# First cross-attention: weighing by three single-pass products, exponentials by head, late division

### What is the reference?

```python
qh = (q @ Wq).reshape(b, l, 16, 64).transpose(0, 2, 1, 3)
kh = (kv @ Wk).reshape(b, s, 16, 64).transpose(0, 2, 1, 3)
vh = (kv @ Wv).reshape(b, s, 16, 64).transpose(0, 2, 1, 3)
qh, kh = rms_norm(qh, q_norm_w), rms_norm(kh, k_norm_w)
scores = einsum('bhld,bhsd->bhls', qh, kh) / sqrt(64)
attn = softmax(where(mask, scores, -1e9), axis=-1)
o = einsum('bhls,bhsd->bhld', attn, vh)
return o.transpose(0, 2, 1, 3).reshape(b, l, 16 * 64) @ Wo
```

### Which lines change?

- The context tokens (now one buffer) and the exponentials are each split into a high part (fp32r) and the rest; the weighing becomes high x high, low x high and high x low, six fp32r matmuls of 400 columns in place of two fp32 ones.
- VectorE's scaling of the scores goes. ScalarE reads the scores' banks itself, one activation for each head (100 columns), with the key's inverse norm as scale and the mask as bias. The banks come free when the exponentials are done.
- High weights are copied by ScalarE in even steps and VectorE in odd ones; VectorE subtracts for the low weights. ScalarE copies the high tokens, GpSimd subtracts for the low ones, in three groups a batch.
- The sums over tokens come out as one column a head (queries on the partitions); VectorE inverts 8 columns. The output product is kept apart by head (two units of four heads) and divided as it is added to x, by one VectorE instruction a head.

```diff
+            def load(b):
+                if not (isinstance(b, int) and b == 0):
+                    sp.wait_ge(s_tok_low, 3 * b)
...
+                for a in range(4):
+                    h = 4 * (i % 2) + a
+                    t = pe.matmul(qb[0:L, 0, a * D:(a + 1) * D], oraw[:, h * L:(h + 1) * L], wvo[:, 8 * half + h, :],
+                                  start=True, stop=True)
...
             def slot(b, i):
-                    pe.wait_ge(s_free, ITEMS * b + i - 1)
+                elif last >= 0:
+                    pe.wait_ge(s_exp, NS * b + step_of[last] + 1)
...
-                for a in range(2):
-                    t = pe.matmul(ring[:, r + a, 0:4 * L], k["ones"][0:SP_MAX, :],
-                                  acc[half][:, a * 4 * L:(a + 1) * 4 * L], start=True, stop=True)
+                for h in range(8):
+                    t = pe.matmul(ring[0:L, r, h:h + 1], acc[half][:, h * L:(h + 1) * L],
+                                  k["ones"][0:SP_MAX, 0:1], start=True, stop=True)
...
             def weigh(b, u, s):
-                pe.wait_ge(s_exp, NS * b + s + 1)
+                pe.wait_ge(s_high[s % 2], CH * b + s // 2 + 1)
                 for a in range(2):
-                    t = pe.matmul(pvb[:, a, 0:4 * L], ctxN[u][0:rows(c), c, :],
-                                  p[s % 4][0:rows(c), a * 4 * L:(a + 1) * 4 * L],
-                                  start=(c == 0), stop=(c == CH - 1))
+                    pe.matmul(pvb[:, a, 0:4 * L], tok_high[0:r, c, :], p_high[s % 3][0:r, halves[a]],
+                              start=(c == 0), stop=False)
+                for a in range(2):
+                    pe.matmul(pvb[:, a, 0:4 * L], tok_low[0:r, c, :], p_high[s % 3][0:r, halves[a]],
+                              start=False, stop=False)
+                pe.wait_ge(s_low, NS * b + s + 1)
+                for a in range(2):
+                    t = pe.matmul(pvb[:, a, 0:4 * L], tok_high[0:r, c, :], p_low[s % 2][0:r, halves[a]],
+                                  start=False, stop=(c == CH - 1))
...
+            def weights(b, u, s):
+                act.wait_ge(s_item, ITEMS * b + i + 1)
+                    act.wait_ge(s_low, NS * b + s - 3)
+                    act.wait_ge(s_acc, NS * b + s - 3)
+                for h in range(8):
+                    t = act.activation(p[s % 4][0:r, h * L:(h + 1) * L],
+                                       ring[0:r, 2 * (i % 2) + h // 4, (h % 4) * L:(h % 4 + 1) * L], ACT.Exp,
+                                       bias=bias[u][0:r, c:c + 1],
+                                       scale=krs[u][0:r, c, 8 * half + h:8 * half + h + 1])
+                t.then_inc(s_exp, 1)
...
                     for i in norms_at[s][:1] if prep else []:
                         square(b + 1, i)
-                    act.wait_ge(s_free, ITEMS * b + item_of[s] + 1)
-                    act.activation(p[s % 4][0:r, :], p[s % 4][0:r, :], ACT.Exp,
-                                   bias=bias[u][0:r, c:c + 1]).then_inc(s_exp, 1)
+                    weights(b, u, s)
+                    if s % 2 == 0:
+                        keep_high_weights(b, s)
                     for i in norms_at[s][1:] if prep else []:
                         square(b + 1, i)
+                    if prep and s in TOKEN_STEPS:
+                        keep_high_tokens(b + 1, TOKEN_STEPS.index(s))
...
+                    t = dve.scalar_tensor_tensor(out=xb, in0=qb[0:L, 0, a * D:(a + 1) * D],
+                                                 scalar=rden[:, half, h:h + 1], in1=xb,
+                                                 op0=ALU.mult, op1=ALU.add)
...
-                    scale_scores(b, u, s)
-                    if 0 <= s - TAIL_STEP < 4 and tail:
-                        invert_sums(b, TAIL_ITEM, s - TAIL_STEP, 2 * b - 1)
...
                     for i in norms_at[s - 1] if prep and s >= 1 else []:
                         sum_squares(b + 1, i)
+                    if s % 2:
+                        keep_high_weights(b, s)
+                    keep_low_weights(b, s)
```

More of the change, by code:

```diff
@@ L420, in cross_attention_0 @@
         ctx_low = [ctx_low, n.sb("ctx_low1", [D, S], F32R)]
-        ctxN = [n.sb(f"ctxN{u}", [SP_MAX, CH, D]) for u in range(2)]
+        tokens = n.sb("tokens", [SP_MAX, CH, D])
+        tok_high = n.sb("tok_high", [SP_MAX, CH, D], F32R)
+        tok_low = n.sb("tok_low", [SP_MAX, CH, D], F32R)
         sq = n.sb("sq", [SP_MAX, 2, 512])
@@ L437, in cross_attention_0 @@
         p = [n.sb(f"p{j}", [SP_MAX, HALF]) for j in range(4)]
+        p_high = [n.sb(f"p_high{j}", [SP_MAX, HALF], F32R) for j in range(3)]
+        p_low = [n.sb(f"p_low{j}", [SP_MAX, HALF], F32R) for j in range(2)]
         acc = [n.sb(f"acc{j}", [SP_MAX, HALF]) for j in range(2)]
         oraw = n.sb("oraw", [D, HALF])
-        rden = n.sb("rden", [D, HALF])
-        onorm = n.sb("onorm", [D, HALF])
+        rden = n.sb("rden", [L, 2, HEADS // 2])
         ring = n.ps("ring", 4)
@@ L445, in cross_attention_0 @@
         qb = n.ps("qb", 1)
-        s_ctx = [n.sem(f"s_ctx{u}") for u in range(2)]
+        s_tokens = n.sem("s_tokens")
+        s_tok_high = n.sem("s_tok_high")
+        s_tok_low = n.sem("s_tok_low")
+        s_high = [n.sem(f"s_p_high{u}") for u in range(2)]
+        s_low = n.sem("s_p_low")
         s_ahead = n.sem("s_ahead")
@@ L483, in cross_attention_0 @@
         item_of = [s + (s >= TAIL_STEP) + (s >= DEN_STEP) for s in range(NS)]
-        INVERT_STEPS = (DEN_STEP, DEN_STEP + 3, DEN_STEP + 4, DEN_STEP + 5)
+        step_of = {i: s for s, i in enumerate(item_of)}
         LAG = 2
-        UNITS = 10
+        UNITS = 12
+        LATE_OUT, QUERIES, TURNS, ABSORBS, OUT = 0, 2, 4, 6, 10
+        TOKEN_STEPS, LAST_TOKEN_STEP = (18, 22), 2
         FIRST_NORM = 3
@@ L494, in unit, with outs_before @@
         def unit(b, i):
-            if isinstance(b, int) and b >= B - 1 and i > 0 or isinstance(b, int) and b >= B:
-                return UNITS * B + (1 if b == B - 1 else 2)  - 1
-            return UNITS * (b + 1) + i - 1
+            if isinstance(b, int) and b == B - 1 and i >= OUT:
+                return UNITS * B + i - OUT
+            if isinstance(b, int) and b == B:
+                return UNITS * B + 2 + i
+            return UNITS * (b + 1) + i - QUERIES
         def twice(b, i):
-            return 3 if isinstance(b, int) and b == -1 and i == 8 else 1
-        before = [("q", 1), ("q", 2)] + [("k", s) for s in range(8)] + [("t", 3), ("t", 4)]
+            return 5 if isinstance(b, int) and b == -1 and i == OUT - 1 else 1
+        def outs_before(b, i):
+            return 4 * b - 2 + i if i < QUERIES else 4 * b + i - OUT
+        before = [("q", QUERIES), ("q", QUERIES + 1)] + [("k", s) for s in range(8)] + [("t", TURNS), ("t", TURNS + 1)]
         for s in range(8, NS):
@@ L521, in load_turned @@
                   .then_inc(s_ctx_in, 16)
-            def load(b, u):
-                sp.dma_start(ctxN[u][0:SP_FULL, :, :].rearrange("p c d -> p (c d)"),
+            def load(b):
+                if not (isinstance(b, int) and b == 0):
+                    sp.wait_ge(s_tok_low, 3 * b)
+                sp.dma_start(tokens[0:SP_FULL, :, :].rearrange("p c d -> p (c d)"),
                              ctxN_d[bass.ds(b, 1), 0:SP_FULL * CH * D].rearrange("b (p n) -> (b p) n", p=SP_FULL))\
-                  .then_inc(s_ctx[u], 16)
-                sp.dma_start(ctxN[u][SP_FULL:SP_MAX, 0:S % CH, :].rearrange("p c d -> p (c d)"),
-                             ctxN_d[bass.ds(b, 1), SP_FULL * CH * D:S * D]).then_inc(s_ctx[u], 16)
+                  .then_inc(s_tokens, 16)
+                sp.dma_start(tokens[SP_FULL:SP_MAX, 0:S % CH, :].rearrange("p c d -> p (c d)"),
+                             ctxN_d[bass.ds(b, 1), SP_FULL * CH * D:S * D]).then_inc(s_tokens, 16)
             load_turned(1)
-            load(0, 0)
-            load(1, 1)
+            load(0)
+            load(1)
             for dst, src in ahead:
@@ L566, in qbank @@
             def qbank(b, i):
-                if not (isinstance(b, int) and b == -1 and i == 1):
+                if not (isinstance(b, int) and b == -1 and i == QUERIES):
                     pe.wait_ge(s_qfree, unit(b, i))
@@ L598, in out_unit @@
                 qbank(b, i)
[L599 to L602, removed]
+                pe.wait_ge(s_oraw, done)
+                for a in range(4):
+                    h = 4 * (i % 2) + a
+                    t = pe.matmul(qb[0:L, 0, a * D:(a + 1) * D], oraw[:, h * L:(h + 1) * L], wvo[:, 8 * half + h, :],
+                                  start=True, stop=True)
                 t.then_inc(s_qunit, 1)
             def slot(b, i):
-                if not (isinstance(b, int) and b == 0 and i < 2):
-                    pe.wait_ge(s_free, ITEMS * b + i - 1)
+                last = i - 2
+                if last in (TAIL_ITEM, DEN_ITEM):
+                    if not (isinstance(b, int) and b == 0 and last == TAIL_ITEM):
```

(148 more changed lines are left out.)

51 lines of the change are left out of this document (19 added, 32 removed).

### What did one profiled run look like?

How to read it: one execution, slowest core, us unless ns; L and a number is a source line. 1 busy time by engine, 2 the same in 40 slices (tenths; PEclk the granted TensorE clock), 3 DMA queues, 4 the chain that set the end, 5 groups by cost and what they waited for, 6 DMA issues and landing times. The chain is left out here.

```text
span 2765.9 us, 42264 instructions
## 1 busy us (share of the span) xinstructions
PE 2555.0 (92%) x13388; PEld 1783.9 (64%) x13388; DVE 1833.8 (66%) x3200; ACT 1325.3 (48%) x2152; POOL 977.8 (35%) x579
## 2 busy tenths in 40 slices
PE   8789999999999999999999959869999999998797
PEld 8657777776777777777777748644454454553675
DVE  5767766776677667776777668876766767764212
ACT  0045454544455445544554436414556566565443
POOL 1025455545554555455555622121121121220211
PEclk6589999999999999999999979868999999999798
DMA  3020000000000000000000000023232332330000
GB/s 94 1 89 14 9 22 23 22 1 23 22 23 1 22 23 22 2 22 22 23 11 1 1 0 1 0 76 107 62 86 60 68 86 54 75 75 1 1 0 12
DMA packets 24531, 87.24 MB, mean 32 GB/s; under 512 B 8203, under 2 KB 10696, under 8 KB 23640
## 3 DMA queue, kind: packets, MB, share of 16 engines
q1 hardware_dynamic: 23920, 84.98, 11.8%
q10 hardware_dynamic: 432, 0.07, 0.0%
HBM read 48.61 MB, written 0.82 MB: 18 GB/s over the span
## 5 line engine op out<-in xcount | busy, mean ns | idle before, releaser
L789 POOL TENSOR_TENSOR acc<-acc,p 120x800 f32<-120x800 f32 (+1 forms) x320 | 608.4, 1901 | 576.5 <-ACT p L727 571.0
L641 PE MATMUL pvb<-p,ctxN 120*128 120x400 f32 (+1 forms) x1536 | 582.2, 500 | 6.2 <-issue 5.7
L856 DVE TENSOR_TENSOR p<-ring,krs 120x800 f32<-120x800 f32 (+1 forms) x384 | 379.3, 988 | 219.1 <-PE ring L631 208.9
L706 ACT ACTIVATE sq<-knb 121x512 f32<-121x512 f32 (+1 forms) x372 | 222.4, 598 | 588.8 <-PE knb L564 324.5
L1736 ACT ACTIVATE c_p<-c_ring 120x400 f32<-120x400 f32 (+1 forms) x768 | 344.7, 501 | 270.5 <-PE c_ring L1658 270.5
L727 ACT ACTIVATE p<-p,bias 120x800 f32<-120x800 f32 (+1 forms) x384 | 367.7, 958 | 138.3 <-DVE p L856 137.9
L641 PEld LDWEIGHTS pvb<-p,ctxN 120*128 120x128 f32 (+1 forms) x1536 | 287.6, 189 | 153.5 <-issue 9.9
L1848 DVE TENSOR_REDUCE c_mx<-c_aux 128x1 f32<-128x480 f32 (+3 forms) x624 | 358.4, 647 | 3.8 <-PE c_aux L1640 0.9
L629 PE MATMUL ring<-qp_high,ctx_high 128*120 128x400 f32 (+1 forms) x768 | 346.6, 451 | 4.9 <-DVE p L856 4.9
L1658 PE MATMUL c_ring<-c_qstack,c_kstack 97*120 97x400 f32 (+1 forms) x768 | 251.1, 408 | 23.7 <-ACT c_p L1736 16.1
L631 PE MATMUL ring<-qp_high,ctx_low 128*120 128x400 f32 (+1 forms) x768 | 265.0, 345 | 0.0
(11 more groups left out here) (249 smaller groups left out, 3927.0 us busy)
## 6 DMA issues: line engine op xcount, KB each, us to landing
c_kstack<-c_khigh SPq DMA_DIRECT2D x128, 180.5 KB, 3.8
ctx_in<-in_ctxT SPq DMA_DIRECT2D x16, 722.0 KB, 4.4
c_ctxT<-in_ctxT SPq DMA_DIRECT2D x16, 722.0 KB, 4.1
c_kstack<-c_klow SPq DMA_DIRECT2D x64, 180.5 KB, 3.8
ctxN<-in_ctxN SPq DMA_DIRECT2D x16, 720.0 KB
w_up<-in_w_up SPq DMA_DIRECT2D x2, 2048.0 KB
w_down<-in_w_down SPq DMA_DIRECT2D x1, 2048.0 KB
w_down<-in_w_down SPq DMA_DIRECT2D x1, 1024.0 KB
```

What stands on the lines that cost most here:

```text
L641: t = pe.matmul(pvb[:, a, 0:4 * L], ctxN[u][0:rows(c), c, :], p[s % 4][0:rows(c), a * 4 * L:(a + 1) * 4 * L], start=(c == 0), stop=(c == C ...
L789: pool.tensor_tensor(acc[half][0:r, :], acc[half][0:r, :], p[s % 4][0:r, :], ALU.add).then_inc(s_acc, 1)
L856: dve.tensor_tensor(p[s % 4][0:r, :].rearrange("p (a h l) -> p a h l", a=2, h=4), ring[0:r, 2 * (i % 2):2 * (i % 2) + 2, 0:4 * L].rearrang ...
```

### How fast was the old version?

| what | value |
|---|---|
| profiled execution | 2767.98 us, span 2765.9 us |
| granted TensorE clock, mean | 0.943 of full speed |
| busy over the span | TensorE 92%, VectorE 66%, ScalarE 48%, GpSimd 35% |
| busy in 630 to 720 us (one batch of this stage: 24 exponentials, 16 of them of 120 tokens) | TensorE 87.15 us, VectorE 63.47, ScalarE 43.93, GpSimd 45.77; granted clock 1.00 |

### Faster or slower?

New time over old: 1.2714, so slower.

The kernel takes 3518.21 us (median of four runs, 3512.72 to 3521.78) against 2767.05: 1.2714 times as long, 95% interval 1.2692 to 1.2736. The direction was forecast, the size was not: 2965 us, 3080 at most.

The account below looks back on a forecast made before the run. ScalarE was to replace TensorE as limit: 94 us of work plus 9 of waits make 103 us a batch for 90, 195 us more over 15 batches; the last batch loses some 8, the tail gains 5. Predicted 2965 us, 2860 to 3080.

Parts of the forecast that it names:

- The direction: Whole kernel: slower with chance 0.91, same 0.02, faster 0.07.
- TensorE's saving: TensorE's weighing: six single-pass products take 1.08 us a step instead of 1.34, freeing 6 us a batch.
- the narrower softmax sums: TensorE's sums over tokens: being narrower, they free about 1 us more a batch.
- ScalarE's time: ScalarE, per batch: short exponentials 60 us (0.31 each), other work 22, high-weight copies 10, tokens 2: 94 us.
- The waits: ScalarE waiting on VectorE's sums of squares: 9 us a batch in all, on top of its work.
- The wait for sums of squares: ScalarE's next square after each of six steps with two key units: waits 1 to 2 us for VectorE.

### Why the direction was right and the size wrong

**The main cause.** The forecast let ScalarE set the pace with 94 us of work and 9 us of waits a batch, 103 for 90. It worked 98.6 us and waited 40: of the 36 us a batch that the forecast lacked, 31 are waits. Two losses add up. One was foreseen: ScalarE's exponentials by head hold it for 2.71 us a step where one activation of 800 columns took 0.96. The other was not: VectorE scaled the scores ahead of the exponential before and could run on; now its in-order program waits for each step's exponentials to make high and low weights, and the small jobs that release the other two engines (sums of squares, the copy of a finished half out of its banks) stand behind them. With VectorE's instructions reordered and nothing else changed, the time fell from 3518 to 3224 us (294 back). With the eight exponentials replaced by two of 400 columns (and the key's inverse norm left out) it fell to 3186 us (333 back). With both it was 2881 us (637 of 751 back). The order cost as much behind the wide exponentials (305 us) as behind the short ones (294), so it is the jobs' place in the queue and not the length of the exponentials that makes that part. Without the split weights neither reaches that size: with the weighing alone put back to plain fp32, which takes VectorE's high and low weights and all the copies away, it was 2915 us, 148 above the kernel before, with the exponentials by head, late division and one-column sums still in place.

**TensorE's saving: nearly right in size, without effect.** Six single-pass products for 1.34 us of fp32 were forecast at 1.08 us and took 1.10 (starts at 1030.55 and 1031.65 us, at full clock). That the narrower softmax sums would free another 1 us a batch was wrong: eight one-column products held TensorE for 1.35 us at full clock (772.62 to 773.97 us in the reordered kernel with wide exponentials), the old ones for 1.03 (864.98 to 866.01 before). Neither shows in the time, because TensorE was no longer the limit: it was busy 75% of the stretch from 600 to 1200 us, where it had been busy 97%.

**ScalarE's time: right.** Forecast were 0.31 us from one short exponential to the next and 94 us of work a batch. Eight took 2.72 us and the last of them 0.46, so (2.72 - 0.46) / 7 = 0.32 us; a batch had 98.6 us. The Trainium skill (ScalarE: Activation LUTs, What ACT_TABLE_LOAD costs) gives an activation 186 ns plus 0.833 a column, 93 more for each pointer operand, and 93 of overlap with its neighbour; that makes an estimate of 455 ns long and 362 apart. The trace agrees on the length (median 457 ns) and has them closer, 320.

**The waits: the step that failed.** The prediction added 9 us of waits a batch, all for sums of squares; measured were 40, some 19 for sums of squares and 20.5 for TensorE's products, which the forecast put at nothing. Four errors made it so.

- The wait for sums of squares was seen but too small: eight waits of 2.4 us on average, 19 in all, instead of six of 1 to 2. Between an exponential and the sums VectorE also makes high weights and the output's additions (1.5 us for four heads), and was held up by GpSimd.
- The half's border was missed. The copy of the finished half out of PSUM stood behind an odd step's exponentials; TensorE idled 6.27 us for it, and ScalarE then 7.70 us for key norms (the longest of its waits). Over the run TensorE and its weight loads waited 134 and 36 us for that copy; in the reordered kernel 14 and 2.
- Low weights were not priced with GpSimd running. They took from 0.99 us up, 1.90 in the median. With GpSimd's sums cut to an eighth of their columns the kernel took 3365 us, 153 less (84 less in the reordered kernel). The Trainium skill (SBUF — State Buffer, Who interferes with whom) says that a VectorE instruction with two SBUF inputs and a GpSimd instruction that reads SBUF share a port pair, and the later one is blocked; the trace agrees, since the median falls to 0.993 us when GpSimd's adds shrink, and a low weight begun at 1030.85 us, 0.57 us into a GpSimd add, ended 0.85 us behind the add. Scaling out of PSUM, which this replaces, had taken 0.93 to 0.99 us throughout.
- TensorE's products were not always there in time even with VectorE's queue in order: ScalarE then still waited 22 us a batch, 16 for key norms and 4.5 for scores. Part of it is a second loop: in the 600 us from 600 to 1200 of that run TensorE waited 26.5 us for ScalarE's squares and 15.6 for its exponentials to free the banks.

**The clock, not forecast.** The granted clock between 600 and 1200 us fell from 1.00 to 0.83. After the 6.27 us of idling it was 0.50 (1019 to 1028 us), the lower level of 1.2 GHz: TensorE's products came 0.33 us apart instead of 0.18, and a weighing took 2.0 us (1026.68 to 1028.68) instead of 1.1. As the waits went the clock came back: 0.91 reordered, 0.98 with wide exponentials as well. What it costs by itself stays open; it was not tried apart from the waits. So does what holds the last 114 us (2881 against 2767), where VectorE is busy 88% of that stretch. Late division and the one-column sums were not tried apart either; in both reordered kernels TensorE's output products wait some 25 us of the 600 for VectorE's additions by head.

### What carries over to other kernels?

When an engine's work moves behind something that another engine makes, list everything else in the first engine's in-order program: each small job behind that wait, which releases another engine, now waits too, and behind an exponential of 1.07 us it cost as much here as behind one of 2.71. Adding up ScalarE's busy time gave 94 us a batch, and the loop took 139; a sum of busy times bounds the time from below only, and the waits round the loop have to be walked with the durations that hold when the neighbours run. If jobs can stand ahead of the blocking wait, placing them there costs nothing: here it gave back 294 us of 751.

### What was not expected of the hardware?

A two-input subtraction of 800 fp32 columns in SBUF on VectorE took from 0.99 to 2.60 us (median 1.90; 0.99 with GpSimd's adds cut to an eighth); VectorE's one-input copy to fp32r of the same size took 0.58 us in the median and up to 1.76; the one of 1.61 us shown above ran while GpSimd added. GpSimd's own adds rose only from a median of 1.90 to 2.04 us.
